# Text scores of heads 0 to 3 and 4 to 7 on the two row halves of the TensorE array

## The edit

GpSimd writes the row twice, side by side (77x128 instead of 77x64). One transpose then gives 128 rows, the 64 channels twice, one under the other, and XT holds both. KX has four heads' copies instead of eight: on rows 0 to 63 those of heads 0 to 3, on rows 64 to 127 those of heads 4 to 7, from a mask that is laid out the same way. The matmul of heads 0 to 3 reads rows 0 to 63 of both operands, and that of heads 4 to 7 rows 64 to 127; they write the same PSUM banks as before.

```diff
-        hmask = sb("hmask", [C, HEADS])
+        hmask = sb("hmask", [P, HEADS // 2])
...
-        XB = [sb(f"XB{i}", [SEQ, C]) for i in range(4)]
-        XT = sb("XT", [C, SEQ])
-        KX = sb("KX", [C, HEADS, SEQ])
+        XB = [sb(f"XB{i}", [SEQ, 2, C]) for i in range(4)]
+        XT = sb("XT", [P, SEQ])
+        KX = sb("KX", [P, HEADS // 2, SEQ])
...
-(hmask[:], hmask_d)
+(hmask[0:C, :], hmask_d[:, 0:HEADS // 2]), (hmask[C:P, :], hmask_d[:, HEADS // 2:HEADS])
...
             def text_turn(j, q):
                 wait_first(z["v9_done"], j + 1)
-                nc.tensor.transpose(PS[0:C, 0, 256:256 + SEQ], XB[q][:, :], ident[0:SEQ, 0:SEQ]
+                nc.tensor.transpose(PS[:, 0, 256:256 + SEQ], XB[q][:, :, :].rearrange("p a c -> p (a c)"),
+                                    ident[0:SEQ, 0:SEQ]
                                     ).then_inc(z["t_done"], 1)
...
                 for s in range(2):
-                    last = mm(PS[0:SEQ, 6 + s, 0:HALFS], XT[:, :], KX[:, 4 * s:4 * s + 4, :])
+                    rows = slice(C * s, C * s + C)
+                    last = mm(PS[0:SEQ, 6 + s, 0:HALFS], XT[rows, :], KX[rows, :, :])
...
-                        fn(XT[:, :], PS[0:C, 0, 256:256 + SEQ], ACT.Copy).then_inc(z["xt_done"], 1)
+                        fn(XT[:, :], PS[:, 0, 256:256 + SEQ], ACT.Copy).then_inc(z["xt_done"], 1)
...
-                        gp.tensor_copy(XB[q][:, :], XNt[:, bass.ds(k * 4 + q, 1), :].rearrange("p o c -> p (o c)"))
+                        gp.tensor_copy(XB[q][:, :, :], XNt[:, bass.ds(k * 4 + q, 1), :].to_broadcast([SEQ, 2, C]))
...
-                        ve.tensor_tensor(KX[:, :, :], bc(XT[:, :].unsqueeze(1), [C, HEADS, SEQ]),
-                                         bc(hmask[:, :].unsqueeze(2), [C, HEADS, SEQ]), ALU.mult
+                        ve.tensor_tensor(KX[:, :, :], bc(XT[:, :].unsqueeze(1), [P, HEADS // 2, SEQ]),
+                                         bc(hmask[:, :].unsqueeze(2), [P, HEADS // 2, SEQ]), ALU.mult
                                          ).then_inc(z["kx_done"], 1)
```

More of the change, by code:

```diff
@@ L285, in early_fusion @@
         consts = [(ident[:], ident_d), (w1c[:], tw1), (w2c[:], tw2), (w3c[:], tw3), (b1c[:], tb1), (b2c[:], tb2), (b3c[:], tb3),
-                  (bias_t[:], bias_d), (hmask[:], hmask_d), (vocab[:], vocab_d), (toki[:], x_txt), (posi[:], pos_ids),
+                  (bias_t[:], bias_d), (hmask[0:C, :], hmask_d[:, 0:HEADS // 2]), (hmask[C:P, :], hmask_d[:, HEADS // 2:HEADS]), (vocab[:], vocab_d), (toki[:], x_txt), (posi[:], pos_ids),
                   (tabs[:], table_d), (embs[:], emb), (iws[:, 0:1], iw), (iws[:, 1:2], pw), (gpre_s[:], gpre),
```

## What the kernel has to compute

```python
for l in range(N_LAYERS):                                   # 6
    xn = _layernorm(x, ln1_w[l], ln1_b[l])                  # [16, 77, 64]
    qkv = xn.reshape(B, S, HEADS, HEAD_DIM).transpose(0, 2, 1, 3)   # 8 heads of 8
    scores = jnp.einsum('bhsd,bhtd->bhst', qkv, qkv) * scale + bias
    attn = jax.nn.softmax(scores, axis=-1)
    out = jnp.einsum('bhst,bhtd->bhsd', attn, qkv)
    x = x + out.transpose(0, 2, 1, 3).reshape(B, S, EMB_DIM)
    ...                                                     # layernorm, gelu feed-forward
```

## The kernel as it stood

| | |
|---|---|
| median of 3 runs | 3228.45 us (3218.06 to 3231.32) |
| profiled execution | 3220.7 us, span 3218.8 us |
| busy share of the span | PE 83%, DVE 67%, ACT 55%, POOL 42% |
| mean granted TensorE clock | 0.866 of full speed |
| text turns | scores from 53.7 us to 1304.9 us after the span's start |

### Its profile

The page is one execution under the profiler, slowest core; times in us unless marked ns, Lnnn a source line. Parts: engine busy times, 40 slices in busy tenths (PEclk is TensorE's granted clock), DMA queues, the critical chain, the costliest instruction groups (busy, mean ns, idle before and its releaser), DMA issues.

```text
span 3218.8 us, 60678 instructions
## 1 busy us (share of the span) xinstructions
PE 2658.4 (83%) x18391; PEld 1726.0 (54%) x18391; DVE 2162.8 (67%) x4880; ACT 1758.5 (55%) x4217; POOL 1344.3 (42%) x1191
## 2 busy tenths in 40 slices
PE   5998989989989989859888888888860778887875
PEld 3655656656656656537676676676650333333332
DVE  4665656656656566547888888878851677777775
ACT  2544444445444444426666667667651776776674
POOL 1001001010010010000377767777778577777777
PEclk9998989989989899868778778778765898999897
DMA  2222212212222222110111211211111111111110
GB/s 71 74 75 59 74 56 76 78 52 75 74 59 74 67 65 76 54 36 19 41 36 46 47 32 34 46 29 28 37 16 22 33 43 42 52 37 35 52 29 16
DMA packets 199832, 158.10 MB, mean 49 GB/s; under 512 B 104627, under 2 KB 178042, under 8 KB 199691
## 3 DMA queue, kind: packets, MB, share of 16 engines
q1 hardware_dynamic: 162379, 139.66, 15.8%
q0 software_dynamic: 37312, 16.67, 2.8%
HBM read 95.74 MB, written 74.37 MB: 53 GB/s over the span
## 4 chain that ended last, share of the span: by engine, by line
issue 38%; PE 27%; POOL 20%; DVE 9%; DMA 4%; ACT 1%; POOLq 1%; DVEq 0%; SPq 0%; ACTq 0%
PE PS L539 24%; POOL slots_scratch L1162 14%; POOL out L1192 4%; DMA out<-OE,IDX 4%; PE PS L608 2%; POOL strs L1143 1%; DVE QT L1626 1%; DVE QT L1623 1%; DVE QT L1620 1%; DVE QT L1625 1%; DVE QT L1616 1%; DVE OE L1627 1%; PE PS L589 1%; DVE QT L1622 1%; POOL rr L1177 1%
## 5 line engine op out<-in xcount | busy, mean ns | idle before, releaser
L1192 POOL DMA_INDIRECT out<-OE,IDX x512 | 537.8, 1050 | 175.5 <-issue 138.1
L1162 POOL DMA_INDIRECT slots_scratch<-ROW,SLOT x432 | 543.7, 1259 | 129.6 <-issue 129.6
L936 ACT ACTIVATE S<-PS,b2c 128x448 f32<-128x448 f32 (+1 forms) x560 | 314.3, 630 | 152.6 <-PE PS L539 152.6
L1152 POOL COPY XB<-XNt 77x64 f32 x96 | 50.7, 528 | 739.7 <-PE PS L539 715.0
L539 PE MATMUL PS<-WQ,XNT 64*119 64x128 f32 x2592 | 311.0, 347 | 19.7 <-issue 0.4
L539 PE MATMUL PS<-H,w2c 64*128 64x224 f32 (+1 forms) x2240 | 310.1, 403 | 13.1 <-ACT S L936 13.1
L539 PEld LDWEIGHTS PS<-WQ,XNT 64*119 64x119 f32 x2592 | 230.8, 221 | 109.3 <-PE PS L539 72.2
L1243 DVE SCALAR_TENSOR_TENSOR TS<-S,PA 128x448 f32<-128x448 f32 x448 | 264.9, 614 | 21.5 <-ACT S L936 18.5
L539 PE MATMUL PS<-HE,W2E 128*64 128x504 f32 x512 | 275.8, 666 | 0.4 <-ACT HE L936 0.4
L539 PE MATMUL PS<-TS,w3c 128*64 128x224 f32 (+1 forms) x2240 | 256.1, 362 | 9.0 <-DVE TS L1243 9.0
L1143 POOL TENSOR_TENSOR strs<-st,halfneg 77x16 f32<-77x16 f32 x13 | 39.7, 3053 | 499.7 <-DVE st L1219 499.7
(11 more groups left out here) (226 smaller groups left out, 5781.2 us busy)
## 6 DMA issues: line engine op xcount, KB each, us to landing
PA<-in_x_pad SPq DMA_DIRECT2D x224, 145.0 KB, 2.9
PB<-in_x_pad SPq DMA_DIRECT2D x224, 116.0 KB, 2.7
R<-slots_scratch SPq DMA_DIRECT2D x129, 133.9 KB
slots_scratch<-zeros SPq DMA_DIRECT2D x96, 178.5 KB, 2.7
X<-h_scratch SPq DMA_DIRECT2D x16, 803.2 KB
out<-ROW SPq DMA_DIRECT2D x16, 803.2 KB
h_scratch<-OT SPq DMA_DIRECT2D x112, 112.0 KB, 1.9
out<-OE,IDX POOLq DMA_INDIRECT x512
```

The lines of the kernel that those rows point to most:

```text
L936: return nc.scalar.activation(o, i, f, **kw)
L1152: gp.tensor_copy(XB[q][:, :], XNt[:, bass.ds(k * 4 + q, 1), :].rearrange("p o c -> p (o c)"))
L1162: gp.indirect_dma_start(out=slots_d[:, :], out_offset=bass.IndirectOffsetOnAxis(ap=SLOT[par][:, j:j + 1], axis=0), in_=ROW[par][:, j, :], ...
L1192: gp.indirect_dma_start(out=out_rows, out_offset=bass.IndirectOffsetOnAxis(ap=IDX[q][:, k4:k4 + 1], axis=0), in_=OE[q][:, k4, :], in_offse ...
```

## Timing with the edit

Run time went down by 1.1%.

| | before | changed |
|---|---|---|
| median | 3226.95 us (4 runs, 3218.06 to 3231.32) | 3192.78 us (4 runs, 3177.02 to 3193.63) |
| ratio | | 0.9886, 95% interval 0.9849 to 0.9923 |
| profiled execution, its span | 3220.7 us, 3218.8 us | 3193.6 us, 3191.2 us |
| mean granted TensorE clock of that execution | 0.866 | 0.853 |

The kernel is 34 us (1.1%) faster by the medians. A second measurement of both, on one chip, gave 3220.10 us and 3189.96 us, ratio 0.9908 (0.9874 to 0.9942).

The account below looks back on a forecast made before the run. The prediction took TensorE to set the pace of the text turns. 96 x (0.46 - 0.04) = 40 us, less 2 us, gave 38 us off 3228.45 us: 3190 us, range 3172 to 3214.

Parts of the forecast that it names:

- main term: Text turns on TensorE: the two score matmuls overlap on the two row halves, gaining 0.46 us a turn.
- the overlapped scores: The four score records of a text turn on TensorE: about 0.77 us instead of 1.23 us.
- That the gain would be kept: TensorE time removed between scores and probability transposes is kept, up to about 0.5 us a turn; beyond that softmax holds it.
- The rival that the prediction called strongest: Softmax-to-PT wait takes back the whole gain, wider transpose and doubled copy cost 6 us and more: 3236 us; no separate chance.
- KX counted as nothing: VectorE's KX product falls from 0.79 to about 0.41 us, counted as nothing because VectorE idled 3.25 us before it.
- The added costs: Wider transpose perhaps 0.04 us a turn; GpSimd's doubled copy at layer starts six times 0.3 us, about 2 us.
- The turns multiplied: The net gain per text turn, 0.46 less 0.04 us, was counted for all 96 turns: 40 us.
- this wait: TensorE's wait for PT, the transposed probabilities: 17.7 us in all, may grow a little; not counted in the sum.

## Afterwards

### Why the prediction was right, and what in it was wrong

The prediction was 3190 us, in a range of 3172 to 3214 us, and 3192.8 us was measured (3190.0 in a second measurement). Its main term was right in cause and size: the two score matmuls of a turn overlap, and an ordinary turn is 0.46 us shorter. Two smaller terms were wrong, one was missing, and part of the close agreement of the totals is luck.

**The cause.** Two matmuls that read different halves of the 128 rows and write different PSUM banks run side by side. Before, the four records of the two score matmuls (64 rows by 308 columns) took 1.23 us, after the change 0.75 us, though a single record is no shorter (419 ns at the least in both). With that one line undone, so that both read rows 0 to 63, the four records took 1.26 us and the kernel 3221.3 us, a ratio of 1.0000 (0.9981 to 1.0019) to the kernel before. The Trainium skill, TensorEngine Tiling (Array Packing), Tiling Modes, says that different tiles can load weights and multiply in parallel; the trace agrees, 0.75 us against 1.23.

**The size of it.** The prediction worked out 0.77 us for the overlapped scores, from the gate matmuls of the same trace, which already used both halves (eight records of 224 columns in 1.03 us). That is how a price for something new is best got: from a form of it that the kernel already runs. It took 0.75 us.

**That the gain would be kept.** The prediction read about 0.5 us of slack in the next chain, from the scores over softmax to the transposes of the probabilities. It held: the turn fell from 10.28 to 9.82 us, 0.46 us. It was only just enough. In the kernel before, TensorE's weight loads had an idle gap of 0.33 us ahead of the transposes that nothing in the profile explained; in the changed kernel the gap is 0.39 us and ends with the exponentials. By these rows a further cut between the scores and the transposes would find VectorE and ScalarE in its way. The rival that the prediction called strongest, that this chain takes back the whole gain (3236 us), did not come.

**KX counted as nothing: a little wrong.** VectorE's product fell from 0.79 to 0.48 us (0.41 was expected). The prediction gave it no value, as VectorE had idled for 3.25 us before it. But the scores also wait for the attention output of the turn before, which VectorE does behind KX. With KX at its full 616 columns and the scores still on the halves, 54 of 72 ordinary turns took 9.90 us instead of 9.82, so the shorter KX is worth 0.08 us in those, 4 us. In the other 18, in the last loop round of each layer, GpSimd copies nothing beside VectorE's products, and they took 9.82 us even so. The idle time in front of an instruction doesn't tell whether what follows it is late; one has to look at who waits for the engine's later work.

**The added costs: not there.** The prediction took off 0.04 us a turn for a transpose with 128 instead of 64 columns of weights and 2 us for GpSimd's doubled copy, 6 us together. The transpose stayed at 230 ns (its weight load went from 113 to 143 ns, beside other work), and TensorE's waits for GpSimd's V copy went from 48.1 to 48.4 us. With both additions and without the overlap the turn was 10.28 us, as before.

**The turns multiplied: not all pay alike.** The prediction took 0.46 us for each of 96 turns, 44 us. At the full clock 72 ordinary turns gave 32.9 us, and the 18 intervals from one loop round of four turns to the next ("group starts") give 0.51 us each (11.07 instead of 11.58 us), 9 us. The five turns with a layer's end give nothing at an equal clock, 57.6 us in both kernels. That makes 42 us.

**The clock: missing in the sum.** From the first to the last transposes of the probabilities, the profiled executions differ by only 27 us. In every group start TensorE waits 0.77 us for ScalarE's copy of the transposed probabilities, before and after the change alike. The prediction named this wait and gave it no price. Behind it TensorE's matmuls ran at the lower clock, 1.2 GHz, in 7 of 18 group starts before the change and in 17 of 18 after it (18 of 18 in a second trace); the granted clock of those group starts is 0.86 or 0.75, that of the others 1.00. All 18 together took 222.4 us in the changed kernel, so 222.4 - 18 x 11.07 = 23 us were lost there, against 215.2 - 18 x 11.58 = 7 us before. The change thus lost 16 us to the clock. When three matmuls that compute nothing filled the wait, all group starts took 11.07 us at a granted clock of 1.00, and the changed kernel took 3172.1 us instead of 3190 to 3193; in the kernel before, the same filling gave 11.58 us at all group starts. Between these two, the ordinary turns and group starts are 42 us shorter with the overlap. So it is shown that with the wait filled this loss is gone, and that the changed kernel had more of the loss.

Why the same wait of 0.77 us pulled the clock down in 7 cases before and in 17 after isn't settled. It is no fixed price of the overlap: with the scores side by side and the full KX, a turn only 0.08 us longer, the clock was low in 7 of 18 group starts, and the text stage took 1212.1 us, 12 us less than in the changed kernel. Nor is it shown that idleness alone does it, as the filling also added matmuls beside the short transposes and the values product.

**Luck in the total.** The text stage is 27 us shorter where 38 were forecast: the added costs that didn't come (6 us) hid part of the 16 us of the clock and of the 2 us that 96 equal turns were too many. The medians lie 34 us apart nevertheless, 7 us more than the text stages. Single executions scatter by more than that: behind the text stage, where all these kernels run the same program, the profiled ones took from 1900 to 1918 us. And the median that the forecast started from, 3228 us of three runs, was high: 13 and 20 later runs of the kernel before had medians of 3220 and 3222 us. From there the same 38 us would have given about 3183 us.

### What to carry to other kernels

- Two independent matmuls whose contraction is 64 rows, as here, can be put on the two row halves if their operands are laid out there. The layout here cost no measurable time: the source row is copied twice side by side, one transpose turns both copies, and the masked operand gets shorter by half.
- Before a gain on TensorE is multiplied by the number of turns, look for short waits of TensorE that recur, and for what the matmuls behind them take. Group the turns by length and by granted clock; here the kinds of 9.82, 11.07, and 12.0 us and more say more than a mean.
- In a loop that TensorE bounds, a wait of under a microsecond can cost more than its own length: behind 0.77 us, group starts here were 0.9 to 2.5 us longer. Matmuls on data that is there anyway, into free PSUM, are a cheap trial of it.

### What the runs showed of the hardware that was not expected

- Filling a wait of TensorE of 0.77 us, which comes once in four text turns, with useless matmuls brought the granted clock of the 10 us around it to 1.00, where one such place without the filling had 0.64 over 8 us, and made the changed kernel about 20 us faster than its unfilled form measured on another chip (3172.1 against 3190 to 3193 us). In the kernel before, where the clock fell at fewer places, it brought 3 us of 3220 (ratio 0.9986, 0.9971 to 1.0001).
- The doubled copy of GpSimd, 77x128 instead of 77x64, had a shorter median than the single one: 644 ns against 755. Alone it takes longer, 283 ns against 228 at the least. The long ones lie beside VectorE's products of two SBUF operands (TS), and end shortly behind them:

```profile
591.19 1.16 DVE L1245 SCALAR_TENSOR_TENSOR TS<-S,PA 128x448 f32<-128x448 f32 x2
...
591.85 0.65 POOL L1154 COPY XB<-XNt 77x128 f32 x1 [9.00 <-PE PS L539]
...
601.84 0.29 POOL L1154 COPY XB<-XNt 77x128 f32 x1 [9.16 <-PE PS L539]
```

  The first copy starts at 591.85 us, while TS runs until 592.35, and takes 0.65 us, until 592.50; the second has no such product beside it and takes 0.29. The Trainium skill, SBUF — State Buffer, Who interferes with whom, says that a VectorE instruction with two SBUF inputs contends with a GpSimd instruction that reads SBUF; the trace agrees. TensorE never waited for these copies within a layer, so their length cost nothing.
